# Scan layers: five of sixteen products with C's row move from VectorE to GpSimd, and their scans write to SBUF

**Trace summary.** One profiled execution on the slowest core, in us unless ns is written; L12 is line 12 of the kernel. 1 busy time (PEld: TensorE's weight loads), 2 busy tenths in 40 slices (PEclk: granted clock), 3 DMA queues, 4 the chain that ended last, 5 costly groups with the idle time before them and its releaser, 6 DMA issues.

```text
span 3502.0 us, 53701 instructions
## 1 busy us (share of the span) xinstructions
PE 2932.0 (84%) x18901; PEld 1877.7 (54%) x19020; DVE 2402.6 (69%) x6084; ACT 2234.7 (64%) x4860; POOL 1394.9 (40%) x1308
## 2 busy tenths in 40 slices
PE   2567899998988999889999876678889989889987
PEld 1346667665645555445555453467644758554344
DVE  2899865567787767767776799986455454666674
ACT  2556655546667776667776776577755867567764
POOL 1555455434346644214565554554311242101320
PEclk9778899999999999999999987799997999889996
DMA  6335333123200011120100123344541354322320
GB/s 232 109 119 155 116 103 88 57 65 104 59 1 1 1 33 40 47 54 15 52 1 1 37 71 98 115 157 144 152 106 53 106 160 136 85 47 61 65 54 9
DMA packets 216900, 272.02 MB, mean 78 GB/s; under 512 B 39544, under 2 KB 154936, under 8 KB 214584
## 3 DMA queue, kind: packets, MB, share of 16 engines
q1 hardware_dynamic: 192312, 191.11, 19.3%
q0 software_dynamic: 24320, 77.47, 7.2%
HBM read 217.02 MB, written 54.00 MB: 77 GB/s over the span
## 4 chain that ended last, share of the span: by engine, by line
PE 47%; DVE 17%; ACT 15%; issue 6%; POOL 4%; DMA 3%; SPq 1%; DVEq 0%; POOLq 0%; ACTq 0%
PE psum L327 41%; ACT scratch L376 8%; DVE scratch L398 7%; PE psum L343 5%; ACT L368 5%; DVE scratch L421 3%; DVE scratch L408 2%; DVE psum L412 1%; POOL slots_in L474 1%; POOL scratch L474 1%; DMA scratch<-L_experts_rows_dram,scratch 1%; SPq L489 1%; DVE scratch L417 1%; ACT psum L376 1%; POOL scratch L468 1%
## 5 line engine op out<-in xcount | busy, mean ns | idle before, releaser
L376 ACT ACTIVATE scratch<-psum 128x512 f32<-128x512 f32 (+5 forms) x1796 | 840.8, 497 | 703.5 <-PE psum L327 569.5
L327 PE MATMUL psum<-scratch 128*128 128x128 f32 (+9 forms) x8016 | 946.0, 325 | 124.9 <-ACT scratch L376 38.6
L468 POOL TENSOR_TENSOR scratch<-scratch 128x512 f32<-128x512 f32 (+3 forms) x536 | 615.2, 1163 | 635.2 <-PE psum L348 207.6
L327 PEld LDWEIGHTS psum<-scratch 128*32 128x32 f32 (+5 forms) x8016 | 599.0, 148 | 461.7 <-issue 194.0
L376 ACT ACTIVATE scratch<-scratch 128x512 f32<-128x512 f32 (+10 forms) x856 | 396.5, 469 | 223.3 <-DVE scratch L398 136.9
L368 ACT ACT_TABLE_LOAD x374 | 479.8, 1283 | 17.0 <-DVE scratch L398 9.9
L398 DVE TENSOR_TENSOR scratch<-psum,scratch 128x512 f32<-128x512 f32 (+3 forms) x696 | 375.8, 551 | 100.5 <-ACT scratch L376 77.2
L343 PE MATMUL psum<-w_constants,scratch 128*128 128x128 f32 (+3 forms) x1944 | 332.2, 293 | 43.3 <-DVE scratch L398 16.0
L412 DVE TENSOR_TENSOR_SCAN psum<-psum,scratch 128x512 f32<-128x512 f32 x256 | 308.6, 1220 | 58.0 <-ACT psum L376 47.3
L421 DVE TENSOR_REDUCE scratch<-psum 128x2 f32<-128x512 f32 (+2 forms) x336 | 224.4, 676 | 172.6 <-PE psum L327 171.4
L348 PE MATMUL psum<-w_constants,scratch 128*128 128x128 f32 x1056 | 205.0, 335 | 160.8 <-DVE scratch L398 158.5
(11 more groups left out here) (108 smaller groups left out, 4272.8 us busy)
## 6 DMA issues: line engine op xcount, KB each, us to landing
scratch<-b_and_c_out SPq DMA_DIRECT2D x256, 256.0 KB
slots_out<-scratch SPq DMA_DIRECT2D x112, 128.0 KB, 2.8
q_stack<-scratch SPq DMA_DIRECT2D x72, 192.0 KB, 3.1
scratch<-q_out SPq DMA_DIRECT2D x96, 96.0 KB
scratch<-slots_in SPq DMA_DIRECT2D x16, 512.0 KB
q_out<-scratch SPq DMA_DIRECT2D x40, 192.0 KB, 3.1
scratch<-slots_in SPq DMA_DIRECT2D x16, 448.0 KB
scratch<-q_stack SPq DMA_DIRECT2D x24, 288.0 KB
```

The costliest lines, as they stand in the source:

```text
L327: return self.engine.matmul(out, lhsT, rhs, start=start, stop=stop, **kw)
L376: return self.engine.activation(out, src, function, **kw)
L468: return self.engine.tensor_tensor(out, a, b, op)
```

**Timings so far.**

- measured time, median of 3 (lowest to highest): 3494.74 (3482.73 to 3494.74)
- profiled execution: its own time / span: 3503.36 / 3502.0
- granted clock of TensorE, mean: 0.924
- PE busy: 2932.0 (84%)
- VectorE (DVE) busy: 2402.6 (69%), 6084 instructions
- ScalarE (ACT) busy: 2234.7 (64%)
- GpSimd (POOL) busy: 1394.9 (40%), 1308 instructions
- chain that ended last, by engine: PE 47%, DVE 17%, ACT 15%, issue 6%, POOL 4%, DMA 3%
- scans of 128 x 512: 256 of 1194/1220/1278 ns (least/median/most)

**Computes.**

```python
def step(h, inp):                                   # over the 256 tokens
    x_t, dt_t, B_t, C_t = inp
    A_bar = 1.0 + A[None] * dt_t[..., None]         # layer 2: exp(A * dt)
    B_bar = B_t[:, None, :] * dt_t[..., None]
    h = A_bar * h + B_bar * x_t[..., None]          # (batch, 256 channels, 16 states)
    y_t = jnp.sum(C_t[:, None, :] * h, axis=-1)     # sum over the 16 states
    return (h, y_t)
```

**Change tried.** In steps 2, 5, 8, 11 and 14 of each batch (all three-apart steps use the same buffer, `h[2]`) the scan writes its states straight into the buffer `h` that held its second operand. GpSimd multiplies that buffer with C's row, in place, right after it has made the `bx` of the next step. The next decay then waits for the scan, not for the product. In the other eleven steps nothing changes. There are 16 batches' worth of scans (8 batches, 2 blocks), so 80 of 256 products change engine. What waits for a product (TensorE's addition, the refill of the ring, and the start of the next stream, which hangs on step 11) now waits for GpSimd in those steps.

```diff
+    ON_POOL = range(2, 15, 3)
...
             for n in range(N):
                 if n:
-                    e.wait_ge(*(yield self["cmul", bt, n - 1]))
+                    e.wait_ge(*(yield self["scanned" if n - 1 in self.ON_POOL else "cmul", bt, n - 1]))
...
-                e.tensor_tensor_scan(self.b, self.b, flat, 0.0, ALU.mult, ALU.add).then_inc(*self.post("scanned", bt, n))
+                e.tensor_tensor_scan(flat if n in self.ON_POOL else self.b, self.b, flat, 0.0, ALU.mult, ALU.add).then_inc(*self.post("scanned", bt, n))
+                if n in self.ON_POOL:
+                    continue
                 e.wait_ge(*(yield self["scanned", bt, n]))
                 e.wait_ge(*(yield self["rows", r, bt, n]))
                 e.tensor_tensor(h, self.B2, over(self.rings[r][:, 1:2, :], [P, D, T]), ALU.mult).then_inc(*self.post("cmul", bt, n))
...
                 e.tensor_tensor(self.h[n % 3], self.dx, over(self.rings[r][:, 0:1, :], [P, D, T]), ALU.mult).then_inc(*self.post("bx", bt, n))
+                if n - 1 in self.ON_POOL:
+                    h, r = self.h[(n - 1) % 3], (n - 1) % self.RINGS
+                    e.wait_ge(*(yield self["scanned", bt, n - 1]))
+                    e.tensor_tensor(h, h, over(self.rings[r][:, 1:2, :], [P, D, T]), ALU.mult).then_inc(*self.post("cmul", bt, n - 1))
```

**Forecast.** The prediction took VectorE to bound the middle of the scan blocks and mostly TensorE the blocks behind. About 40 us gained, less 10 us, left about 30 us (0.9%): 3464 us, range 3432 to 3500.

**Effect.** Slower: a run takes 0.82% more time than it did.

| | before | after |
|---|---|---|
| median (lowest to highest) | 3494.73 (3482.47 to 3499.27, 10 runs) | 3520.25 (3506.45 to 3536.04, 10 runs) |
| ratio, 95% interval | | 1.0082 (1.0062 to 1.0103) |
| span of the profiled execution | 3502.0 | 3522.5 |
| VectorE busy | 2402.6 | 2392.6 |
| GpSimd busy | 1394.9 | 1494.8 |

The kernel became 25.5 us slower, outside the predicted range. VectorE's 80 products are gone, yet it is only 10.0 us less busy.

A forecast was written before the change was run, and what follows sets the result against it.

The forecast's parts named there:

- VectorE is the limit in the scans, and 80 products of 676 ns less (54 us) are worth some 40 us: Mid scan blocks: VectorE sets the pace for an estimated three quarters of steps, so about 40 of 54 us count.
- GpSimd has room for 102 us more: Scan blocks: GpSimd takes 80 products at 1.28 us; around 160 to 260 us, 42.3 us idle covers 17 us new work.
- I take off 10 us for held-up work, late additions, slower VectorE work and the new order: Scan steps and merge: 10 us deducted for GpSimd's fixed-order delays, later additions and refills, slower SBUF operations and merged order.
- VectorE's operations on SBUF may run slower beside GpSimd: Scan steps: VectorE's SBUF operations may slow beside GpSimd's product; no size of its own, within the 10 us deduction.
- The blocks behind the scans begin sooner by the gain: Later blocks, bound mostly by TensorE, should start earlier by the gain, about 30 us.
- The way to the other side: Scan steps: GpSimd stalls, late `bx` costs VectorE 0.6 us per step beyond saving, order costs more; 3515 us; slower: chance 0.11.

**Why the prediction was wrong.**

The kernel became slower because GpSimd's product and the order that the merge made around it (with the filling matmuls and table loads that it adds) together cost far more than was taken off for them: 57.6 us, where 10 were forecast. With the moved product left out on GpSimd and the order of before kept, the kernel measured 3458.4, which is 32.0 us under the kernel before beside it. The kernel after, with the product and in its new order, is 25.5 us over the kernel before, so the two together take back 57.6 us. Each alone is enough to turn the gain into a loss: with the order of before, the product costs 75.7 us; without the product, the new order costs 45.3 us.

- **VectorE is the limit in the scans, and 80 products of 676 ns less (54 us) are worth some 40 us.** Right in kind, a little large. With those products removed and done by no engine, in the old order, the kernel went from 3490.5 to 3458.4: three fifths of the 54 us, where three quarters were estimated, and this includes what the earlier decays and additions bring.
- **GpSimd has room for 102 us more.** Right by the sum of busy time (it rose by 99.9 us, to 42%), wrong as an argument. An engine with a fixed order is not free when it is idle: it may stand waiting for a scan, or be in a run of indirect DMAs, of which seventeen in a row held GpSimd for 21.2 us in the kernel after. From the times at which the trace shows the semaphores of the scan and of the product rise, the median product of those 80 steps comes as soon after its scan as before (1.71 us against 1.70), but the mean went from 1.69 to 3.19 us, and 9 of the 80 came over 8 us after. GpSimd's old scan work (`bx`, `dx` times B's row) could more often bear such a delay, since in the trace before it is ready 8.0 us on average before its scan starts. The product has less reserve: TensorE's additions, and all that stands behind them, stood waiting for it 26 times in the kernel after, 60.8 us in all.
- **I take off 10 us for held-up work, late additions, slower VectorE work and the new order.** This is the step that failed: 57.6 us came, 48 more than were taken off. There are two ways to split it, and the terms are not independent. In the order of before, the change measured 3534.1, so the product costs 75.7 us. Of these, TensorE's waits are 34 (with them taken away 3500.1), and GpSimd's added work may be about 17 (the kernel before with 80 products more on GpSimd, for which nothing waits, took 17.1 us longer); the runs do not split the other 25. The new order then gives 18 back (25.5 us over the kernel before instead of 43.6). Or, beginning with the order: the new order without the product measured 3503.7, so it costs 45 us, and the product about 12 more. Either one, the new order or the product in the old order, is enough to eat the 32 us. Why the new order costs 45 us was not followed to its end; its traces show VectorE's operations on SBUF 27 us longer in all, and other waits, some of them at GpSimd's run of seventeen indirect DMAs.
- **VectorE's operations on SBUF may run slower beside GpSimd.** Seen, but not sized. In the trace before, the tensor_tensor of 128x512 with both operands in SBUF takes 686 ns on average (41 of them) where no GpSimd product overlaps it, and 1448 ns (18) where one covers over three tenths of it. The product from PSUM and SBUF takes 681 and 679 ns, the scan 1222 and 1220. In the kernel after, the same SBUF form takes 684 and 1499 ns. By the Trainium skill, page "GPSIMD Engine Reference", section "8. Key points", GpSimd shares its SBUF interfaces with VectorE, with contention for VectorE instructions with two SBUF inputs or in a 2-port performance mode. For two SBUF inputs the trace agrees, by these rows; the 2-port mode was not looked at. VectorE gave back 24.6 of its 60 us in the new order (2368.0 without the product, 2392.6 with it), and the rise lies in its instructions that touch SBUF alone.
- **The blocks behind the scans begin sooner by the gain.** So it was in the order of before without GpSimd's product: the fourth stream left its first scan at 440.6 us instead of 464.9, and the last one left the second scan at 2386.3 instead of 2421.0. In the kernel after it was not so. The first stream did leave its first scan at 191.8 us instead of 205.3, but the fourth left it at 470.7 instead of 464.9, and the second scan was left at 2433.2; the merge also gave the later blocks another order.
- **The way to the other side** was put as GpSimd stalled in its fixed order, scans that wait for a late `bx`, 0.6 us in each of 80 steps beyond the saving, and some cost of the changed order, with 3515 us. The time was near, partly by luck: 80 x 0.6 us beyond the saving would be 48 us over the kernel before and not 20, and the scans hardly waited, since VectorE's wait for GpSimd before the 128x512 scans went from 7.9 to only 11.8 us (11.0 into PSUM, 0.8 into SBUF). GpSimd's stalls were there, but TensorE's additions waited for them, and the order was the large term.

How far the order goes by chance is shown by one constant of the merge, which no instruction holds: with 80 in place of 100 the kernel before took 3601.2 and the kernel after 3500.9. The 25.5 us is therefore the difference of two draws, and no verdict on the move in general. What holds is that in the order of before the move loses 43.6 us (3534.12 against 3490.48).

**What to carry to other kernels.**

Idle time of an engine with a fixed order is only room for work that can be late: ask of each instruction that is moved there how long the next one may wait, and what the longest run of other work ahead of it is (here up to seventeen indirect DMAs, one every 1.26 us). Where the program's order comes from a greedy merge, a local change redraws the whole order, and with it what the builder adds by itself; measure it once with the old order kept and once with the cost of the move left out, before the end time is put down to the change. Relief of a VectorE that was full in parts of this kernel brought three fifths of the busy time removed (32 of 54 us), so do not count on all of it, and check what of its other work reads two operands from SBUF while GpSimd is at work.

**What the runs showed that was not expected.**

- The scan of 128x512 takes as long into SBUF as into PSUM (1212 against 1221 ns, means over the kernel after), and is not slowed beside GpSimd (1222 ns without a GpSimd product over it, 1220 with one). One of its operands lies in PSUM; a scan of this size with both in SBUF is in no run. A tensor_tensor of 128x512 with both operands in SBUF beside a GpSimd product takes 1.45 to 1.50 us instead of 0.69 (means in the kernels before and after), more than the 1.3 us of the product itself.
- Indirect DMAs hold GpSimd 0.95 us each with 0.30 us between them, so a run of eight keeps it for 10 us.
- One constant of the merge moved the kernel before by 110 us (3.2%), four times the effect under study. Most of its instructions are the same in another order; 64 filling matmuls and 16 table loads (20.5 us of ScalarE) come on top.
- TensorE's waits for the moved product were worth 34 us in one order and nothing measurable in another: the total of a wait in the profile (128.3 and 60.8 us) does not tell what its removal brings.
